# Edges sorted by destination block on chip, and a narrower aggregation in the edge MLP of a graph network

### Which function is being tuned?

```python
edge_feat = jnp.concatenate([x[src], x[dst], edge_attr], axis=-1)
h = mish(edge_feat @ W1 + b1)
messages = mish(h @ W2 + b2)
agg = jax.ops.segment_sum(messages, dst, num_segments=x.shape[0])
u = mish(jnp.concatenate([x, agg], axis=-1) @ W3 + b3)
out = u @ W4 + b4
y = x + out          # then a layer norm
```

### What was edited?

In the stage of the edge sums the edges get a slot each, sorted by the block of 128 nodes of their destination: masks of the four blocks, a count by matmuls, ranks by a triangular matrix, the blocks padded to whole tiles. There are then 68 tiles instead of 64 (34 rounds instead of 32). A DRAM buffer of 8704 rows is filled with blanks; in the first graph-attention stage GpSimd scatters the edges (64 features, source, destination) into it, and it is read back in order. The transposes of the edge features move from the edge sums to the stage of the node products. In the edge MLP the gathers take the sorted sources and destinations; the one-hot has 128 columns, is the stationary operand, and a tile is added by 2 matmuls of 512 columns to the PSUM bank of its block, whose number PE reads from SBUF. The aggregate thus lies by nodes, and the output stage transposes it.

```diff
@@ -807,30 +809,38 @@
...
-    ea = cx.sb("ea", [P, ET, EA], F32, tmp)
+    ea = cx.ea
...
-        sp.dma_start(ea[:], io["edge_attr_64"].rearrange("(p t) f -> p t f", p=P)).then_inc(sem["ea"], 16)
+        sp.dma_start(ea[:, 0:ET, 0:EA], io["edge_attr_64"].rearrange("(p t) f -> p t f", p=P)).then_inc(sem["ea"], 16)
...
+        sp.wait_ge(sem["blank"], 2)
+        sp.dma_start(st["edge_dram"].rearrange("(t p) f -> p t f", p=P),
+                     blank[:].unsqueeze(1).to_broadcast([P, ST, EA + 2])).then_inc(st["s_blank"], 16)
...
+        order_pool(pool, order)
+        pool.memset(blank[:, 0:EA + 1], 0.0).then_inc(sem["blank"], 1)
+        pool.memset(blank[:, EA + 1:EA + 2], -1.0).then_inc(sem["blank"], 1)
...
+        order_vector(dve, cx, order)
+        dve.tensor_copy(ea[:, 0:ET, EA], cx.src_f[:])
+        dve.tensor_copy(ea[:, 0:ET, EA + 1], cx.dst_f[:])
...
-        def transposed(i, u):
-            act.wait_ge(sem["tr"], i * U + (u + 1))
-            act.activation(cx.eaT[:, bass.ds(i * (U * P) + u * P, P)], ps[:, 5 + u % 2, 0:P], ACT.Copy
-                           ).then_inc(sem["eaT"], 1)
-
...
+        order_tensor(pe, cx, order)
...
-                pe.wait_ge(sem["eaT"], i * U + (u + 1))
-                pe.transpose(ps[:, 5 + u % 2, 0:P], ea_hl[:, u % R].rearrange("p k f -> p (k f)").bitcast(F32),
-                             cx.ident[:]).then_inc(sem["tr"], 1)
...
+def order_vector(dve, cx, o):
...
+    dve.tensor_scalar(o.blk[:], cx.dst_i[:], 7, None, ALU.logical_shift_right).then_inc(s["blk"], 1)
+    dve.wait_ge(s["blk"], 1)
+    for b in range(NT):
+        dve.tensor_scalar(o.mask[:, b, :], o.blk[:], float(b), None, ALU.is_equal).then_inc(s["mask"], 1)
...
+    dve.tensor_copy(o.per_tile[:].rearrange("p h c -> p (h c)"), ps[:, 7, 0:2 * P]).then_inc(s["per_tile"], 1)
+    dve.wait_ge(s["rank"], 1)
+    dve.tensor_scalar(o.total[:], ps[:, 7, 2 * P:2 * P + NT], float(P - 1), None, ALU.add).then_inc(s["total"], 1)
...
+    dve.tensor_scalar(o.pad[:], o.total[:], 7, 7, ALU.logical_shift_right, ALU.logical_shift_left).then_inc(s["pad"], 1)
...
+        dve.tensor_tensor(o.base[:, b:b + 1], o.base[:, b - 1:b], o.pad[:, b - 1:b], ALU.add).then_inc(s["base"], 1)
...
+    for b in range(NT):
+        dve.scalar_tensor_tensor(out=o.slot_b[:, b, :], in0=ps[:, 7, b * ET:(b + 1) * ET], scalar=o.base[:, b:b + 1],
+                                 in1=o.mask[:, b, :], op0=ALU.add, op1=ALU.mult).then_inc(s["slot_b"], 1)
...
+    dve.tensor_reduce(o.slot[:], o.slot_b[:].rearrange("p b t -> p t b"), AX.X, ALU.add).then_inc(s["slot"], 1)
...
+    dve.tensor_copy(cx.slot_i[:], o.slot[:])
+    dve.wait_ge(s["tile"], NT - 1)
+    dve.tensor_copy(cx.tile_block[:], o.tile_f[:, NT - 2, :])
+    dve.tensor_scalar(cx.tile_node[:], o.tile_f[:, NT - 2, :], float(P), None, ALU.mult)
...
+def order_tensor(pe, cx, o):
...
+        m = pe.matmul(ps[:, 7, h * P:(h + 1) * P], mask[:, h * P:(h + 1) * P], o.ones[:], start=True, stop=True)
...
+    pe.matmul(ps[:, 7, 0:2 * P], o.tri[:], mask, start=True, stop=False)
+    for h in range(2):
+        pe.matmul(ps[:, 7, h * P:(h + 1) * P], o.per_tile[:, h, :], o.pre[:, 0:P], start=False, stop=False)
+        m = pe.matmul(ps[:, 7, 2 * P + 2 * h:2 * P + 2 * h + 2], o.per_tile[:, h, :], o.pre[:, P:P + 2],
...
@@ -957,6 +1060,16 @@
...
+            sp.wait_ge(st["s_scatter"], 16 * ET)
+            sp.dma_start(cx.ea[:], st["edge_dram"].rearrange("(t p) f -> p t f", p=P)).then_inc(st["s_sorted"], 16)
+
+    if x_in is not None:
+        @block.gpsimd
+        def _(pool):
+            pool.wait_ge(st["s_blank"], 16)
+            for t in range(ET):
+                pool.indirect_dma_start(st["edge_dram"], Offset(ap=cx.slot_i[:, t:t + 1], axis=0), cx.ea[:, t, :], None
+                                        ).then_inc(st["s_scatter"], 16)
...
+    @block.gpsimd
+    def _(pool):
+        pool.wait_ge(st["s_sorted"], 16)
+        pool.tensor_copy(cx.src_e[:], cx.ea[:, :, EA])
+        pool.tensor_scalar(cx.dst_e[:], cx.ea[:, :, EA + 1], 0.0, None, ALU.max)
+        pool.tensor_tensor(cx.dst_local[:], cx.ea[:, :, EA + 1], cx.tile_node[:], ALU.subtract)
+        for i in range(NT):
+            tiles = slice(i * Q, (i + 1) * Q)
+            pool.wait_ge(sem["hi"], i + 1)
+            pool.tensor_tensor(ea_hl[:, tiles, 1, :], cx.ea[:, tiles, 0:EA], ea_hl[:, tiles, 0, :].bitcast(F32),
+                               ALU.subtract).then_inc(sem["lo"], 1)
 
     @block.vector
...
+        for g in range(1, G, 2):
+            dve.wait_ge(sem["ea_tr"], g + 1)
+            dve.tensor_copy(cx.eaT[:, g * C:(g + 1) * C], ps[:, 4 + g % 4, :]).then_inc(sem["eaT"], 1)
...
         act.wait_ge(st["s_w6"], 16)
-        split.scalar(act, 0, 2 * CT)
+        split.scalar(act, 0, 4)
+        act.wait_ge(st["s_sorted"], 16)
+        for i in range(NT):
+            tiles = slice(i * Q, (i + 1) * Q)
+            act.activation(ea_hl[:, tiles, 0, :], cx.ea[:, tiles, 0:EA], ACT.Copy).then_inc(sem["hi"], 1)
+            split.scalar(act, 4 + i, 5 + i)
+        for g in range(0, G, 2):
+            act.wait_ge(sem["ea_tr"], g + 1)
...
         split.tensor(pe, 0, 2 * CT, s_mm=sem["mm"])
+        for g in range(G):
+            if g < NT:
+                pe.wait_ge(sem["out"], g + 1)
+            elif g % 2:
+                pe.wait_ge(sem["eaT"], (g - NT) // 2 + 1)
+            else:
+                pe.wait_ge(sem["eaT_act"], (g - NT) // 2 + 1)
+            pe.wait_ge(sem["lo"], (4 * g + 3) // Q + 1)
+            for u in range(4):
+                t = pe.transpose(ps[:, 4 + g % 4, u * P:(u + 1) * P],
+                                 ea_hl[:, 4 * g + u].rearrange("p k f -> p (k f)").bitcast(F32), cx.ident[:])
+            t.then_inc(sem["ea_tr"], 1)
...
@@ -1378,13 +1528,13 @@
     nc, io = cx.nc, cx.io
     tmp = ExitStack()
     B = 2
-    NB = ET // B
+    NB = ST // B
...
-    g = cx.sb("g", [P, 2, B, C], F32, tmp)
+    g = cx.ea[:].rearrange("p t f -> p (t f)")[:, 0:4 * C].rearrange("p (r u c) -> p r u c", r=2, u=B)
...
-    oh = cx.sb("oh3", [P, 2, B, N], F32R, tmp)
+    oh = cx.sb("oh3", [P, 2, B, P], F32R, tmp)
...
                 pool.indirect_dma_start(g[:, b % 2, u, :], None, st["xa_dram"],
-                                        Offset(ap=cx.src_i[:, tile:tile + 1], axis=0)
+                                        Offset(ap=cx.src_e[:, tile:tile + 1], axis=0)
...
                 pool.wait_ge(s_a[(b % 2) * B + u], 16 * (b // 2 + 1))
                 pool.indirect_dma_start(g[:, b % 2, u, :], None, st["xb_dram"],
-                                        Offset(ap=cx.dst_i[:, tile:tile + 1], axis=0), compute_op=ALU.add
+                                        Offset(ap=cx.dst_e[:, tile:tile + 1], axis=0), compute_op=ALU.add
                                         ).then_inc(s_b[(b % 2) * B + u], 16)
...
-                    dve.tensor_scalar(oh[:, r, u, :], cx.iota_h[:], cx.dst_f[:, bass.ds(at(B, u), 1)],
+                    dve.tensor_scalar(oh[:, r, u, :], cx.iota_h[:, 0:P], cx.dst_local[:, bass.ds(at(B, u), 1)],
...
                 for u in range(B):
-                    for c in range(CT):
-                        for a in (mh, ml):
-                            m = pe.matmul(ps[:, 4 + c, :], a[:, 1 - r, u, c * P:(c + 1) * P], oh[:, 1 - r, u, :],
-                                          start=False, stop=False)
+                    of = pe.value_load(cx.tile_block[0:1, bass.ds(at(B, u - B), 1)], min_val=0, max_val=NT - 1)
+                    for a in (mh, ml):
+                        m = pe.matmul(ps[:, bass.ds(of + 4, 1), :].rearrange("p o c -> p (o c)"), oh[:, 1 - r, u, :],
+                                      a[:, 1 - r, u, :], start=False, stop=False)
...
+        for n in range(1, NT, 2):
+            dve.tensor_copy(agg[:, n, :], ps[:, 4 + n, :]).then_inc(sem["agg"], 1)
+        split.vector(dve, 0, 2)
         for c in range(1, CT, 2):
+            dve.wait_ge(sem["tr"], c + 1)
             dve.tensor_copy(aggT[:, c, :], ps[:, 4 + c, :]).then_inc(sem["aggT"], 1)
...
+        for n in range(0, NT, 2):
+            act.activation(agg[:, n, :], ps[:, 4 + n, :], ACT.Copy).then_inc(sem["agg"], 1)
+        act.wait_ge(st["s_w8"], 32)
+        split.scalar(act, 0, 2)
         for c in range(0, CT, 2):
+            act.wait_ge(sem["tr"], c + 1)
             act.activation(aggT[:, c, :], ps[:, 4 + c, :], ACT.Copy).then_inc(sem["aggT"], 1)
-        act.wait_ge(st["s_w8"], 32)
-        split.scalar(act, 0, CT)
+        split.scalar(act, 2, CT)
...
+        pe.wait_ge(sem["agg"], NT)
+        for c in range(CT):
+            for n in range(NT):
+                t = pe.transpose(ps[:, 4 + c, n * P:(n + 1) * P], agg[:, n, c * P:(c + 1) * P], cx.ident[:])
+            t.then_inc(sem["tr"], 1)
```

More of the change, by code:

```diff
@@ L29 @@
 ET = E // P
+ST = ET + NT
 H0, D0 = 8, 64
@@ L270, in attention_scores @@
     Wq, Wk, Wv = (cx.wA[:, i] for i in range(3))
-    split = Split(cx, "s0x", cx.eaT[:, 0:E // 2],
```

(141 more changed lines are left out.)

### What does the profiler show before the change?

One profiled execution on the slowest core, in us unless ns is written; L12 is line 12 of the kernel. 1 busy time (PEld: TensorE's weight loads), 2 busy tenths in 40 slices (PEclk: granted clock), 3 DMA queues, 4 the chain that ended last, 5 costly groups with the idle time before them and its releaser, 6 DMA issues. The chain is left out here.

```text
span 1266.6 us, 16597 instructions
## 1 busy us (share of the span) xinstructions
PE 1060.9 (84%) x5289; PEld 869.6 (69%) x5289; DVE 889.9 (70%) x1704; ACT 640.0 (51%) x969; POOL 314.3 (25%) x269
## 2 busy tenths in 40 slices
PE   4949986699997888779798597479999999999864
PEld 3727765488885666668686475367888888888653
DVE  3548878988865656946774545438888888888656
ACT  4443321243432434644464252257888888888551
POOL 0017742155510000000000000255444444442010
PEclk9978995599998898899898797779999999999987
DMA  5084002144412006010003301374454444452100
GB/s 177 34 341 135 3 2 67 36 130 124 128 46 84 1 1 232 1 34 1 1 1 142 91 1 50 109 211 96 91 99 99 97 94 95 94 99 50 25 0 33
DMA packets 46566, 99.94 MB, mean 79 GB/s; under 512 B 14016, under 2 KB 14016, under 8 KB 45888
## 3 DMA queue, kind: packets, MB, share of 16 engines
q0 software_dynamic: 21504, 50.61, 18.0%
q1 hardware_dynamic: 22912, 44.66, 10.1%
q10 hardware_dynamic: 2112, 4.19, 0.9%
HBM read 86.87 MB, written 12.58 MB: 79 GB/s over the span
## 5 line engine op out<-in xcount | busy, mean ns | idle before, releaser
L182 PE MATMUL ps<-parts 128*128 128x512 f32 x792 | 197.6, 411 | 40.6 <-DVE parts L169 39.6
L182 PEld LDWEIGHTS ps<-parts 128*128 128x128 f32 x792 | 156.9, 200 | 80.9 <-DVE parts L169 27.7
L1443 POOL DMA_INDIRECT g<-xa_dram,src_i x64 | 70.7, 1105 | 567.7 <-POOLq L65 454.6
L1449 POOL DMA_INDIRECT g<-xb_dram,dst_i x64 | 100.8, 1576 | 56.8 <-DMA g<-xa_dram,src_i 47.0
L139 PE MATMUL ps<-W2h,hh 128*128 128x512 f32 x256 | 101.1, 395 | 4.6 <-DVE hl L1490 4.6
L1577 PE MATMUL ps<-oh,mh 128*128 128x512 f32 x256 | 99.8, 390 | 1.1 <-DVE ml L1509 1.1
L139 PE MATMUL ps<-W2l,hh 128*128 128x512 f32 x256 | 100.5, 393 | 0.0
L139 PE MATMUL ps<-W2h,hl 128*128 128x512 f32 x256 | 100.1, 391 | 0.0
L1577 PE MATMUL ps<-oh,ml 128*128 128x512 f32 x256 | 99.6, 389 | 0.0
L451 POOL DMA_INDIRECT wA<-v_dram,dst_i x64 | 71.4, 1116 | 111.8 <-DVE xT L536 94.9
L837 POOL DMA_INDIRECT sg<-s_dram,pair_i x64 | 64.1, 1001 | 108.0 <-DMA s_dram<-wB 88.8
(11 more groups left out here) (303 smaller groups left out, 2511.9 us busy)
## 6 DMA issues: line engine op xcount, KB each, us to landing
s_dram<-wB SPq DMA_DIRECT2D x4, 2048.0 KB, 6.8
wB<-in_L_gnn_W_dram SPq DMA_DIRECT2D x4, 2048.0 KB, 12.0
wA<-in_L_gnn_W_dram SPq DMA_DIRECT2D x3, 2048.0 KB, 11.3
wB<-in_L_gnn_W_dram SPq DMA_DIRECT2D x1, 4096.0 KB, 15.3
ea<-in_edge_attr_dram SPq DMA_DIRECT2D x1, 2048.0 KB, 11.0
wA<-in_L_gnn_Wfc_dram SPq DMA_DIRECT2D x1, 2048.0 KB, 20.0
wA<-in_L_gnn_Wq_dram ACTq DMA_DIRECT2D x1, 1024.0 KB, 5.6
wA<-in_L_gnn_Wk_dram ACTq DMA_DIRECT2D x1, 1024.0 KB, 11.2
```

Of the source, the lines that this page charges most:

```text
L182: m = pe.matmul(self.ps[:, bank + n, :], a[:, i % 2, 0, cols], b[:, i % 2, 1, :], start=first and j == 0, stop=last and j == 2)
L1443: pool.indirect_dma_start(g[:, b % 2, u, :], None, st["xa_dram"], Offset(ap=cx.src_i[:, tile:tile + 1], axis=0)).then_inc(s_a[(b % 2) * B ...
L1449: pool.indirect_dma_start(g[:, b % 2, u, :], None, st["xb_dram"], Offset(ap=cx.dst_i[:, tile:tile + 1], axis=0), compute_op=ALU.add).then_ ...
```

### How long did it take before?

| what | value |
|---|---|
| time, median of 3 runs | 1269.39 us (1268.48 to 1270.88) |
| the profiled execution | 1268.4 us, its span 1266.6 us |
| PE busy | 1060.9 us, 84% |
| VectorE (DVE) busy | 889.9 us, 70% |
| ScalarE (ACT) busy | 640.0 us, 51% |
| GpSimd (POOL) busy | 314.3 us, 25% |
| granted TensorE clock, mean | 0.907 |
| edge sums, first to last one-hot matmul | 96.7 to 182.0 us |
| two graph-attention stages and output (about) | 350 to 640 us |
| node products of the edge MLP, barrier behind them | about 780 to 811 us |
| edge MLP, first gather to last aggregation matmul | 811.8 to 1195.7 us |

### What did the forecast say?

PE was taken as not the only limit: a VectorE-ScalarE loop and one over PE's second layer bound the edge MLP. Terms +3, +11, -8, +4 and +3 sum to +13 us: 1282 us, range 1265 to 1300.

### What happened to the run time?

Run time went up by 0.76%.

The changed kernel takes 1281.42 us (median of 11 runs, 1274.18 to 1283.51) against 1270.88 us of the kernel before in the same runs: ratio 1.0076, 95% interval 1.006 to 1.0092, so slower by about 10.5 us. The profiled execution took 1278.86 us, with a span of 1276.5 us.

The account below looks back on a forecast made before the run.

Parts of the forecast that it names:

- The edge MLP: Edge MLP: rounds fall from 10.92 to 10.35 us, but padding makes 34 of 32, 352 against 349 us, so +3 us.
- a loop of VectorE and ScalarE: Edge MLP: h's product, its split, the copy of x1, sigmoid to next sine take 10.23 us, no matmul waited for.
- one of VectorE and PE's second layer: Edge MLP: low part, second layer's 24 matmuls, x2 and one-hots come to about the same length as 10.23 us.
- VectorE's own wait for PE: Edge MLP: VectorE's wait of 1.04 us before x2 lies beside the 10.23 us loop and shrinks.
- The edge sums: Edge sums: load of edge_attr doubles, +11 us, against about -8 us for the 64 transposes that leave.
- a load of the edge features: Edge sums: VectorE waits 11.09 us for edge_attr; cut into 256-byte pieces the load is estimated to double, +11 us.
- the transposes that leave: Edge sums: 64 transposes leave, a guess of 0.13 us each, about -8 us.
- The node products: Node stage: 68 transposes with 17 evacuations of about 0.7 us on two engines, behind the last copies, +4 us.
- The scatter: Sorting, scatter and reload of the edges hide under waits, with no time added.
- The output: Output stage: copying and transposing the aggregate adds 3 us.
- much faster: Edge MLP: VectorE-ScalarE loop gives way, rounds about 9.3 us, kernel about 1246 us; chance of any faster outcome 0.17.

### Why the prediction came out right, and which of its steps did not

The main cause: the time went up by 10.5 us because the edge MLP, where the change saves a fifth of PE's matmuls, gained nothing (386.7 us before, 386.6 after), while the work around it added about 10 us in the profiled executions: +10.7 us in the stage of the node products, +3.1 us in the first graph-attention stage, +2.3 us in the output, against -6.2 us in the edge sums.

**The edge MLP: right in what limits it.** A round is two tiles of 128 edges. The prediction said that PE, though busy all the time, was not the only limit: a loop of VectorE and ScalarE of 10.23 us, and one of VectorE and PE's second layer of about the same length, would stop the fall at about 10.35 us a round, and the 34 rounds that padding makes of 32 would use it up. Rounds fell from 10.92 to 10.22 us, which by itself shortens this stage by 20.6 us in 32 rounds (386.7 to 366.1 us with the narrow aggregation alone), and two more rounds cost 20.4 us: -0.1 us where 3 us more were foreseen. That PE is freed and waits shows in the trace: it is busy 86.7 of 100 us instead of 100, and its first matmul of the second layer waits 1.0 to 1.7 us for the low part of h, which VectorE makes. One step missed: VectorE's own wait for PE, ahead of its addition to the second layer's product, was to shrink and stayed at 0.99 us of 1.04, as the second of these loops holds it. That nothing of the sorting holds the round was shown by running the narrow aggregation alone, unsorted in 32 rounds: the round was again 10.22 us and the kernel took 1252.8 us, 17.8 us less than before. PE's reads of the block number were not it either: with a fixed bank the round stayed at 10.22 us. That the loop of VectorE and PE holds it was shown in two steps: moving an arctan of 1.04 us out of ScalarE's part gave 0.07 us a round; building the one-hots where VectorE waits for PE as well gave another 0.39 us, 9.76 us a round, and the kernel took 1268.1 us. That ScalarE's loop would hold about the same length by itself is read from the trace and not shown by a run.

**The edge sums: the step that failed.** The prediction added 3 us there: 11 us for a load of the edge features that would double when cut into 256-byte pieces, less 8 us for the transposes that leave. The load landed in 15.8 us instead of 11.0, so VectorE's one-hots began 4.7 us later in the stage, not 11; the sorting fitted into that wait (VectorE was through with it 9.3 us before the load). And the loop without transposes saved 11.0 us, from 92.6 to 81.6 us between the first one-hot and the next stage. PE's busy time in that loop fell from 87.0 to 76.6 us, at a granted clock of 0.96 in both. Both terms were mis-sized, and the sum was 9 us off. No run changed the load or the transposes alone. The Trainium skill, "DMA: Bandwidth & Descriptors", Specifications, names 512 bytes as the smallest transfer at line rate; the landing times here, 4.8 us more for the same 2 MB in 256-byte pieces, agree in direction. Between 88 and 96 us DMA moved 230 GB/s, against 371 in the kernel before; the fill of the blanks was issued only at 96.9 us, so most of the load ran without it.

**The node products: under-sized.** Foreseen were 4 us for 68 transposes and their evacuation at the end; the stage grew by 10.7 us. The transposes and what follows cost 3.3 us (from the last product to the next stage, 9.35 us instead of 6.04). The rest was not in the sum at all: while GpSimd subtracted the high from the whole edge features (2.3 us each, four times), four of VectorE's subtractions of 0.69 us took 1.75 to 2.84 us, each ending 0.55 us behind GpSimd's, and PE waited for them (2.49, 0.35 and 2.41 us). With GpSimd's subtractions moved to VectorE the stage fell from 44.6 to 38.5 us, so 6.1 us were theirs; about 1.3 us have no cause shown. The kernel as a whole took 1280.0 us then, not clear of the changed kernel's 1281.4 us, so that its time gains by this is not shown. The Trainium skill, "SBUF — State Buffer", section "SBUF: two separate sides", describes the port pair that VectorE and GpSimd share as an exclusive lock, held for a whole instruction, which a VectorE operation with two SBUF inputs needs too against a GpSimd operation that reads SBUF; the trace agrees: all four of these subtractions have both inputs in SBUF, and they do not run at a lower rate but end a fixed 0.55 us after GpSimd does.

**The scatter: a missed term.** The prediction let sorting, scatter and reload hide under waits. The sorting and the blanks did. The scatter did not: 64 of them, 1.32 us apart on average, fill 83.3 us of a stage that had 87.9 us, the reload is issued when the last has landed, and the barrier waits for that. Of the changed kernel, the list of the scatters (duration in ns, minimum, median and maximum, then the starts of the first and the last) and the last one in GpSimd's timeline:

```profile
L1071 POOL DMA_INDIRECT edge_dram<-ea,slot_i x64: 965/972/1345, 471.4 to 554.7; - x64
...
554.66 0.97 POOL L1071 DMA_INDIRECT edge_dram<-ea,slot_i  x1 [0.30 <-issue]
```

SyncE's timeline has the reload, and its first DMA of the next stage:

```profile
557.54 0.75 SPq L1064 DMA_DIRECT2D ea<-edge_dram  x1
561.75 5.89 SPq L1055 DMA_DIRECT2D g2pr<-in_L_gnn_a_src_dram  x1
```

Ahead of the next stage VectorE stood idle at the barrier for 0.94 us in the kernel before, and for 4.01 us here. The profiled execution was a favourable one: in four other runs with the scatter in this place the stage took 92.3 us instead of 91.0, and the second graph-attention stage 108.4 us instead of 106.9. With scatters and reload issued one stage earlier, in 96 us in which GpSimd had nothing else to do, the first graph-attention stage was back at 88.0 us, the earlier stage stayed at 96.1 us, and the kernel took 1275.8 us.

**The output: about right.** Copying and transposing the aggregate cost 2.3 us, of 3 foreseen.

So it is in part luck that the forecast 1282 us stands so near the measured 1281.4 us: the edge sums came out 9 us and the edge MLP 3 us better than its sum, the node stage and the scatter 10 us worse. What it got right by its reasons is the edge MLP, the term that decided between slower and much faster.

### What carries over to other kernels?

A saturated engine is a limit, not necessarily the only one: before pricing the work taken from it, follow the loops that close through the other engines from round to round (product, split, copy, activation chain) and add them up without it; here they left 0.7 us a round of the 2.7 us that 12 matmuls, 0.227 us from start to start, take. Padding to whole tiles is paid in full rounds, so 2 rounds in 32 took nearly all of it. Work handed to an idle GpSimd was not free here where VectorE read two SBUF operands at that time, nor where a row of indirect DMAs ended close to the stage's barrier: look for both before counting it as hidden.

### What was unexpected of the hardware?

GpSimd's subtraction of 128 x 1088 floats took 2.3 us, against 1.28 us for the same on VectorE, and VectorE's two-operand subtractions beside it were held up by it: each ended about 0.55 us behind it. A PE register read from SBUF ahead of a matmul with a bank chosen at run time showed as 0.40 us of PE's time at most in the round shown, and cost nothing where PE had slack.
